# ScalarE's order in a round: the exponential before the copies of a new qkvw unit

### Which function is being tuned?

```python
# x: (32, 256, 128) f32;  H = 16, G = 4, HD = 2
xn = _layernorm(x, axis=-1)
# attention: qkvw = xn @ w_qkvw; q, k, v, w are its quarters by group
q, k, v = (shp(q), shp(k), shp(v))          # (B * G, S', H, HD)
scores = q @ k.swapaxes(-2, -1) * scale     # 16 x 16 for each token
attn = jax.nn.softmax(scores, axis=-1)
o = (attn @ v).swapaxes(1, 2).reshape(B, S, dim)
s = o * w.reshape(B, S, dim) @ w_out
# experts: y = xs + relu(h @ W1e.T + b1e) @ W2e.T + b2e for the chosen e
g = _silu(alpha * y + (1.0 - alpha) * feats)
x = x + s * g
```

### Which lines change?

In a round in which both occur, ScalarE does the exponential of the next round first and then the copies of the new unit. The other engines' lists are the same. A round without a new unit has the same order as before.

```diff
                 for q in range(NQ):
                     n = bg * NQ + q
                     late, sums, quads = order(n)
+                    if 1 <= n < NS - 1:
+                        exp(n + 1)
                     for kind, c, j in step_uses(n):
                         evac(kind, c, j, next_bank(kind, c, j), (q // 2 + 2) % NI)
-                    if 1 <= n < NS - 1:
-                        exp(n + 1)
                     ffn = ffn_tiles(bg, q)
```

### What does the profiler show before the change?

How to read it: one execution, slowest core, us unless ns; L and a number is a source line. 1 busy time by engine, 2 the same in 40 slices (tenths; PEclk the granted TensorE clock), 3 DMA queues, 4 the chain that set the end, 5 groups by cost and what they waited for, 6 DMA issues and landing times.

```text
span 631.4 us, 17923 instructions
## 1 busy us (share of the span) xinstructions
PE 502.5 (80%) x7132; PEld 391.0 (62%) x7132; DVE 551.0 (87%) x696; ACT 359.8 (57%) x866; POOL 286.6 (45%) x215
## 2 busy tenths in 40 slices
PE   2999887075636699897988899979999989989653
PEld 1998775043414477675775778657776758867333
DVE  6986999998898979897998969897999995899883
ACT  3776645245323257676755667665757556666490
POOL 3220688888883032333453533232353533355163
PEclk9999958687877699998999999998999989999877
DMA  9999916444445766667698666664696866767799
GB/s 247 328 374 291 307 36 214 101 102 102 105 101 114 156 144 136 124 143 144 123 212 167 144 136 119 144 136 91 139 186 139 174 123 132 145 140 147 186 237 189
DMA packets 89793, 102.25 MB, mean 162 GB/s; under 512 B 6576, under 2 KB 72688, under 8 KB 85872
## 3 DMA queue, kind: packets, MB, share of 16 engines
q0 software_dynamic: 23888, 47.34, 40.9%
q1 hardware_dynamic: 65728, 53.73, 29.6%
q10 hardware_dynamic: 96, 0.03, 0.0%
HBM read 46.39 MB, written 28.47 MB: 119 GB/s over the span
## 4 chain that ended last, share of the span: by engine, by line
PE 56%; POOL 17%; issue 10%; ACT 8%; DVE 5%; DMA 4%; ACTq 0%; SPq 0%; POOLq 0%; DVEq 0%
POOL xs_dram L467 16%; PE part_ps L815 15%; PE bank L841 9%; PE bank L851 8%; PE bank L781 6%; PE part_ps L740 4%; ACT WW L633 3%; PE part_ps L828 3%; DMA WW<-w_dram 2%; PE bank L733 2%; PE bank L792 2%; PE bank L833 2%; PE bank L777 1%; DMA EXY<-Bb 1%; ACT x_bg L582 1%
## 5 line engine op out<-in xcount | busy, mean ns | idle before, releaser
L815 PE MATMUL part_ps<-EXY,ident 32*32 32x384 f32 x4096 | 133.7, 550 | 48.1 <-DVE OO L1133 38.9
L1108 DVE TENSOR_TENSOR EXY<-EXY,VW 128x2048 f32<-128x2048 f32 x64 | 146.4, 2290 | 19.1 <-ACT EXY L620 13.4
L473 POOL DMA_INDIRECT z_dram<-XH x72 | 130.0, 1806 | 48.6 <-ACT XH L640 31.9
L815 PEld LDWEIGHTS part_ps<-EXY,ident 32*32 32x32 f32 x4096 | 72.0, 109 | 93.1 <-issue 69.3
L467 POOL DMA_INDIRECT xs_dram<-XH,slot x64 | 101.8, 1590 | 50.6 <-DVE slot L1035 31.4
L676 ACT ACTIVATE parts<-part_ps 128x1536 f32<-128x1536 f32 x32 | 46.4, 1450 | 129.3 <-PE part_ps L815 129.3
L488 POOL DMA_DIRECT2D EXY<-Bb x29 | 26.5, 915 | 193.9 <-DVE Bb L1064 193.9
L633 ACT ACTIVATE WW<-bank,WW 128x128 f32<-128x128 f32 x288 | 82.6, 382 | 24.8 <-PE bank L841 24.8
L1060 DVE TENSOR_TENSOR EXY<-QK 128x2048 f32<-128x2048 f32 x32 | 73.2, 2288 | 24.1 <-PE part_ps L815 23.4
L841 PE MATMUL bank<-WW 128*128 128x128 f32 x576 | 83.5, 291 | 11.6 <-ACT WW L633 8.9
L841 PEld LDWEIGHTS bank<-WW 128*128 128x128 f32 x576 | 76.5, 206 | 16.3 <-issue 13.6
(11 more groups left out here) (135 smaller groups left out, 660.1 us busy)
## 6 DMA issues: line engine op xcount, KB each, us to landing
EXY<-Bb POOLq DMA_DIRECT2D x29, 1024.0 KB, 8.0
WW<-w_dram SPq DMA_DIRECT2D x72, 258.0 KB, 2.8
xs_dram<-Bb POOLq DMA_DIRECT2D x6, 780.0 KB, 10.8
XH<-xs_dram SPq DMA_DIRECT2D x72, 65.0 KB, 2.6
EXY<-in_L_attn_x SPq DMA_DIRECT2D x8, 512.0 KB, 5.6
x_bg<-in_L_attn_x SPq DMA_DIRECT2D x8, 512.0 KB
z_dram<-EXY SPq DMA_DIRECT2D x8, 512.0 KB, 9.7
out<-in_L_attn_x SPq DMA_DIRECT2D x8, 512.0 KB, 8.2
```

The source lines that it names most:

```text
L473: pool.indirect_dma_start(out=z_dram, in_=ysb[:, k % NYS, :], in_offset=None, out_offset=bass.IndirectOffsetOnAxis(ap=xs[:, k % NXS, D + 1 ...
L815: ins = pe.matmul(part_ps[cols, i, 0:3 * N], ident[rows, rows], triple(n)[rows, :, key * N:(key + 1) * N], start=(g == 0), stop=(g == H // ...
L1108: ins = dve.tensor_tensor(view(triple(n)[:, ev_at(n) + d, :]), view(triple(n)[:, e_at(n), :]), keys(VW[:, m, d, 0, p0:p0 + HP, :]), ALU.mult)
```

### How long did it take before?

| | |
|---|---|
| median of 3 runs | 629.72 us (624.5 to 630.7) |
| the profiled execution | 633.14 us, span 631.4 us |
| TensorE busy | 502.5 us (80%) |
| VectorE busy | 551.0 us (87%) |
| ScalarE busy | 359.8 us (57%) |
| GpSimd busy | 286.6 us (45%) |
| the exponential, L620 | 32 times, 61.2 us busy |
| chain of waits, by engine | PE 56%, POOL 17%, issue 10%, ACT 8%, DVE 5% |

### Did it help?

Slower: a run takes 1.9% more time than it did.

With the exponential first the kernel takes 640.74 us (median of 5 runs, 639.16 to 644.25), and the kernel before, in 5 runs beside it, 630.68 us. It is slower by 10.1 us between the medians. The ratio, formed from all the runs, is 1.0188, 95% interval 1.015 to 1.0226, which is 11.9 us (9.5 to 14.3) on 630.68 us. The profiled execution was the longest of the five, 644.25 us with a span of 642.5 us.

A forecast was written before the change was run, and what follows sets the result against it. TensorE, with ScalarE's copies in its loop, was taken to bound the kernel. Delays of 4.7, 1.0, twice 1.9 and 1.4 us, in all 10.9 us, less about a third, gave about 7 us more: 637 us, range 629 to 643 us.

The forecast's parts named there:

- TensorE sets the pace in the rounds with FFN tiles: Once FFN tiles run, TensorE with ScalarE's copies sets the pace; between 250 and 560 us its fills idle only 0.4 us.
- The 13.4 us that VectorE waited for the exponential are worth nothing: In ten rounds the change can remove these waits, but an earlier VectorE only waits longer for TensorE's partial sums.
- The strongest way to the other side: Where VectorE and TensorE are nearly level, half of 13.4 us comes through: 623 us; chance of over 1% faster 0.08.
- The third fill waits for the first copies: Four quarters of a unit fill through two banks, so the exponential ahead of the copies delays the third fill, usually 0.8 us.
- The size of a round's delay: Usual even round: 1.91 us exponential against 1.12 us ScalarE idle time, 0.8 us; six such rounds 4.7 us, round 24 1.0 us.
- The 1.9 us of rounds 10 and 18: In these two rounds ScalarE comes late and has no idle time before the copies, so each costs 1.9 us.
- the 1.4 us of round 26: Round 26 was put at 1.4 us of delay.
- A third of the delay would disappear in waits elsewhere: About a third of 10.9 us taken off where TensorE's lateness disappears in waits for VectorE or stores, leaving about 7 us.
- The even rounds before 8 count nothing: In the even rounds before 8 TensorE has slack, so no delay was counted there.

### Why was the prediction right, and where its sum was off?

The main cause of the outcome: the exponential ahead of the copies delays the first copies of a new qkvw unit, the third of its four fills waits for them because the fills take turns in two PSUM banks, and TensorE, which hardly ever waits for VectorE once the FFN tiles run, carries that delay to the end. From the first fill to the next partial sums it takes 9.1 us more in sum over the ten even rounds 8 to 26, 76.3 us against 67.2 us, and the kernel takes 10.1 us more, 640.74 against 630.68 us. With the exponential at the same place but cut to an eighth of its columns, so that the copies came on time, the kernel took 630.72 us, against 629.36 us for the kernel before beside it. With the third and fourth fill in two banks of their own the order with the exponential first took 622.75 us and the old order 619.63 us: it costs 3.1 us, near the noise of four runs each, where the fills need not wait for the first copies, and 10.1 us where they must.

- TensorE sets the pace in the rounds with FFN tiles, not VectorE, although VectorE is the busier one (87% against 80% of the span): right. What told it was where the idle time stands. VectorE waited 23.4 us for TensorE's partial sums, while TensorE, between 250 and 560 us, had no recorded wait of note for VectorE; the 38.9 us that its sums waited for VectorE in the whole span lie outside. The Trainium skill, Perfetto Trace Analysis, section Identifying the Most-Contended Engine, ranks engines by occupancy but warns that TensorE's busy share is no good measure of its headroom; going by the two busy shares here one would have taken VectorE, and the runs show that it was not VectorE.
- The 13.4 us that VectorE waited for the exponential are worth nothing: right. They vanished, and the waits for the partial sums grew by 24.0 us. With the two extra banks in both orders, the order without these waits was no faster than the one with 12.0 us of them (622.75 against 619.63 us). With the exponential of these rounds cut to an eighth, the waits were gone too, and at 630.72 us the kernel was no faster than before. The strongest way to the other side, that half of the 13.4 us would come through and the time be 623 us, did not happen for this reason.
- The third fill waits for the first copies: right. It waits 0.42 us in seven of the even rounds 8 to 26, 1.94 us in rounds 10 and 18, and 1.04 us in round 26. The Trainium skill, Perfetto Trace Analysis, section Matmuls, advises that independent groups rotate through different PSUM banks so that copying one out overlaps the matmuls of the next; this case agrees: two more banks were worth 18.0 us in the new order (640.74 against 622.75 us, with 630.68 and 629.36 us for the kernel before beside them) and 9.7 us in the old one.
- The size of a round's delay, put at the exponential's 1.91 us less ScalarE's 1.12 us of idle time: 0.8 us was too high for the usual round. In round 20 the copies come later relative to the first fill by only 0.52 us (1.72 against 1.20 us): the exponential began 0.08 us before the first fill, where ScalarE had come free 0.07 us after it in the kernel before, and the copy began 0.16 us before the exponential's recorded end (447.74 against 447.90 us). The time from the first fill to the next partial sums grows by 0.56 to 0.69 us in these rounds, about 0.6 us. The 1.9 us of rounds 10 and 18 measured 1.7 and 1.9 us, and the 1.4 us of round 26 measured 1.4 us. In all 9.1 us where the prediction had 10.9 us.
- A third of the delay would disappear in waits elsewhere, so 7 us and 637 us: this term failed. No third of it is seen to disappear: 9.1 us of delay stand beside 10.1 us of lost time. The allowance had no row behind it, and the undiscounted sum, 10.9 us, was nearer. The predicted 637 us was 3.7 us low, of which 1.0 us is its start from 629.72 us, the median of the first three runs; the range of 629 to 643 us held the time. The two errors of the sum had opposite signs: the rounds were 1.8 us too high, the allowance took off 3.6 us.
- The even rounds before 8 count nothing: borne out. With the new order in rounds 2, 4 and 6 alone the kernel took 629.64 us, against 629.36 us; the interval of that run would allow 4.0 us, but in its trace the time from the first fill of round 8 to that of round 26 is 304.7 us, as in the kernel before (305.2 us), where the full change has 317.1 us.

Open stays how the 9.1 us and the loss of the whole kernel, 10.1 us between the medians, fit together in detail. The 9.1 us come from one profiled execution of each kernel, and these differ elsewhere too. In that of the kernel after, TensorE waited once, in round 13, for weights by DMA:

```profile
332.71 2.08 PE L841 MATMUL bank<-WW 128*128 128x128 f32 x8 [4.54 <-DMA WW<-w_dram]
```

The granted clock was 0.50 (the lower level, 1.2 GHz) between 332.7 and 336.6 us, and this tile's matmuls took 3.93 us, up to the partial sums at 336.64 us, where those of a tile 10 us earlier, at a clock of 1.00, took 1.96 us (322.11 to 324.07 us). That is some 6.5 us in one place. The kernel before has two such waits, of 0.95 and 1.27 us. On the other side, the execution of the kernel after is 3.4 us ahead at the first fill of round 8 (232.15 against 235.51 us). The late weights are not the cause of the 9.1 us, which were taken from other stretches, and the time from the first fill to the next partial sums is short again with the exponential cut to an eighth (67.7 us in sum) and with the extra banks (60.1 us). In the traces of those two kernels, which also have the exponential first, the longest wait of this kind is 1.30 and 1.52 us. But whether the new order makes late weights more likely was not tested, so a share of theirs in the difference of the medians is not excluded.

### What carries over to other kernels?

When an instruction is moved ahead of another engine's copies, look at the receiver of each: here the moved one fed an engine with slack (VectorE) and the delayed ones freed banks for the engine with hardly any (TensorE), so the wait that was removed and the wait that was made were not of equal worth. Price the move by the idle time just before the delayed instruction (1.12 us here, against 1.91 us for the exponential), round by round, since the rounds in which that idle time is missing pay nearly the whole length (1.7 and 1.9 us here). The difference was a little high in the usual round, 0.8 us for a measured 0.6 us. And do not discount such a sum unless a row shows the slack that would absorb it.

### What was not expected of the hardware?

Two banks cost TensorE time even where the profile shows hardly a wait. In the kernel before, the fills had 0.4 us of recorded idle time between 250 and 560 us, yet with the third and fourth fill in other banks the stretch from the first fill to the next partial sums became shorter in each of the ten rounds, from a usual 6.63 us to a usual 5.77 us, and the kernel from 629.36 to 619.63 us. Most of the 0.86 us is visible in the fills and in the matmuls behind them. Round 20 of the kernel before, and then the same instructions in the old order with the extra banks:

```profile
438.47 3.96 PE L781 MATMUL bank<-wq,xnT 128*128 128x128 f32 x32
...
442.38 0.30 PE L833 MATMUL bank<-ident,XH 128*128 128x128 f32 x1
...
442.51 1.12 PE L841 MATMUL bank<-WW 128*128 128x128 f32 x8
443.87 0.10 PEld L848 LDWEIGHTS bank<-b2x,ones 128*128 128x128 bf16 x1 [0.43 <-issue]
443.88 0.23 PE L848 MATMUL bank<-b2x,ones 128*128 x1 [0.25 <-issue]
```

```profile
428.35 2.05 PE L785 MATMUL bank<-wq,xnT 128*128 128x128 f32 x16
...
432.02 0.27 PE L840 MATMUL bank<-ident,XH 128*128 128x128 f32 x1
...
432.13 1.06 PE L848 MATMUL bank<-WW 128*128 128x128 f32 x8
432.91 0.10 PEld L855 LDWEIGHTS bank<-b2x,ones 128*128 128x128 bf16 x1
433.02 0.22 PE L855 MATMUL bank<-b2x,ones 128*128 x1
```

From the first fill to the transpose behind the fourth it takes 3.91 us in the first (442.38 - 438.47) and 3.67 us in the second (432.02 - 428.35). From the start of the eight matmuls to that of the small one it takes 1.37 us in the first (443.88 - 442.51) and 0.89 us in the second (433.02 - 432.13), with 0.43 us ahead of the weight load put down to issue in the first. Together that is 0.72 of the 0.86 us. A gap of this kind was not tested by itself. That it follows from the wait for the copies of the third fill, which stands ahead of the transpose in TensorE's list, and behind which TensorE reaches its next instructions late, is only a guess.
